# Spreading the look-ups of the next super-block over all eight steps of a graph-attention loop

## The chip, the cores and the metric

The kernel runs on one core of one Trainium2 chip. The metric is device time in microseconds (us), from the start to the end of one execution. A core has five engines that run their own instruction streams and meet only at semaphores: TensorE (PE in the profile, with PEld for its weight loads), VectorE (DVE), ScalarE (ACT), GpSimd (POOL) and SyncE (SP).

## What is computed

A graph-attention layer over 6,250 nodes and 100,000 edges sorted by source node, and after it a routed feed-forward block. The change touches only the edge part of the first layer:

```python
h = (x @ W).reshape(N, H, F)                  # H = 4 heads, F = 64
h_l = (a_l * h).sum(-1)
h_r = (a_r * h).sum(-1)
e = leaky_relu(h_l[row] + h_r[col], 0.2)      # one score per edge and head
m = segment_max(e, row)
ex = exp(e - m[row])
att = ex / segment_sum(ex, row)[row]
out = segment_sum(att[:, :, None] * h[col], row)
```

What follows it (layer norms, the gate, two chosen experts) is the same in both kernels.

## The kernel before

**Tiles, super-blocks, steps.** The edges are sorted by row on the chip and laid out in tiles of 128 edges. Rows of the graph fall into bins of 128, and a tile belongs to one bin. There are TILES = 832 tiles, in BLOCKS = 26 super-blocks of T = 32 tiles. A super-block is worked through in `window(k, u, ...)`, in STEPS = 8 steps of PER = 4 tiles. Each of PE, DVE and ACT has its own `window`, a loop body of two windows (u = 0, 1) in a `Fori`, and the last one or two windows written out after it.

**Gathers (POOL, L416).** For each tile one indirect DMA fetches 128 rows of 260 values (h and h_r of the edge's column node) from the table in HBM into `rows`. There are two buffers of 32 tiles. The gathers of super-block k + 2 come in four groups of GROUP = 8; each group first waits until PE has summed the eight tiles of super-block k that it overwrites (`s_sum`). All 832 gathers are issued one after the other from POOL's queue.

**Look-up of h_l (PE and ACT).** For the coming super-block n = k + 1 the row numbers are transposed on PE (`turn_ids`, L659) and copied by ACT (`copy_ids`, L500). Then, for each of eight steps j: `spread` broadcasts the row numbers of four tiles over all partitions with four small matmuls into one PSUM bank (L670); `onehots_t` turns them into transposed one-hots with two ACT operations (L509 Abs, L511 Relu); `look_up` multiplies these with the table of h_l, in four small matmuls (L680) whose bins are first loaded into PE registers. `spread` of step j + 1 waits for the Abs of step j, since both use the bank SPREAD, and `look_up` of step j waits for the Relu of step j. At the end ACT copies the result out (`copy_looked_up`, L526).

**Segment maxima (DVE and PE).** `turn_hr` (PE, L688) waits until all gathers of super-block n have landed; then follow `tile_ends`, `turn_ends`, `carries`, `turn_carries`, `segment_maxima`, `turn_highest`, `exponents`, handed to and fro between DVE and PE in steps 4 to 7, and last `weights` (ACT, L530 to L533), without which the next window can't start.

**Sums (PE, DVE, ACT).** In each step DVE multiplies the gathered rows by their weights (`weigh`, L1106, one step ahead); PE multiplies each tile by its one-hot in f32 (`sum_step`, L717, two records of the trace for each tile) into four PSUM banks in turn; DVE adds each result to the sum of its bin (`add_up`, L1122). A sum waits for the add that frees its bank, an add for the add before it. ACT makes the one-hots with `one_hot` (four Abs a step, L516, and one Relu, L520), for two steps at a time.

**Order before.** PE does all eight spreads and look-ups of super-block n in steps 0 to 3 of window k, two of each per step, between the halves of the sums, and ACT two `onehots_t` per step beside them. `look_up(n, 2q)` stands in the same step, right behind `spread(n, 2q)` and half of a step's sums. Steps 4 to 7 hold the hand-overs of the segment maxima.

Of the kernel before, what the change touches and what calls it, by code (L numbers as in the profile page):

```python
# [14 lines left out]
P = 128  # L15
# [12 lines left out]
ds = bass.ds  # L28
# [13 lines left out]
def gat_moe_block(nc, x, src, dst, gat_w, a_l, a_r, w_r, b_r, w_1, b_1, w_2, b_2, gamma, beta, out):  # L42
# [50 lines left out]
    with ExitStack() as ctx:  # L93
# [225 lines left out]
        ids_at = 3 * P  # L319
# [125 lines left out]
        def _(act):  # L445
# [52 lines left out]
            def copy_ids(n, u):  # L498
                act.wait_ge(s_ids, n + 1)
                act.activation(ids_t[:, u, :], ps[:, 1, ids_at:ids_at + P // 2].bitcast(BF16), ACT.Copy, scale=STEEP).then_inc(s_idst, 1)  # L500
# [12 lines left out]
            def one_hot(batch, w):  # L513

                for t in range(BATCH):
                    act.activation(onehot[:, w, t, :], iota_1[:, :], ACT.Abs, scale=-1.0, bias=slot_s[:, ds(batch * BATCH + t, 1)]).then_inc(s_near, 1)  # L516
                for k in range(2):
                    act.wait_ge(s_near, (batch + 1) * BATCH - (1 - k) * PER)
                    half = onehot[:, w, k * PER:(k + 1) * PER, :].rearrange("p t n -> p (t n)")
                    act.activation(half, half, ACT.Relu, scale=-1.0, bias=ones[:, 0:1]).then_inc(s_onehot, 1)  # L520
# [21 lines left out]
            one_hot(0, 0)  # L542
# [3 lines left out]
            copy_looked_up(0, at_start=True)  # L546
            weights(0, 0)

            def window(k, u, gathered):
# [22 lines left out]
            window(BLOCKS - 2, 0, None)  # L572
            for q in range(0, STEPS - 2, 2):
                k = BLOCKS - 1
                act.wait_ge(s_sum, k * T + q * PER)
                one_hot(k * (STEPS // 2) + q // 2 + 1, (q // 2 + 1) % 2)
# [34 lines left out]
        def _(pe):  # L611
# [46 lines left out]
            def turn_ids(n):  # L658
                pe.transpose(ps[:, 1, ids_at:ids_at + P // 2].bitcast(BF16), slot_b16[:, ds(n * T, T), :].rearrange("p t h -> p (t h)"),  # L659
                             ident_b[:, :]).then_inc(s_ids, 1)  # L660
# [50 lines left out]
            def sum_step(k, u, q, half=(0, PER)):  # L711
                if half[0] == 0:
                    pe.wait_ge(s_onehot, k * STEPS + q + 1)
                    pe.wait_ge(s_msg, k * STEPS + q + 1)
                for t in range(q * PER + half[0], q * PER + half[1]):
                    pe.wait_ge(s_add, k * T + t + 1)
                    pe.matmul(ps[:, 4 + t % 4, 0:HW], onehot[:, q // 2 % 2, t % BATCH, :], rows[:, u, t, :],  # L717
                              start=True, stop=True).then_inc(s_sum, 1)
# [3 lines left out]
            turn_ids(0)  # L722
# [15 lines left out]
            def window(k, u, gathered):  # L738
                n = k + 1
                spread_factor(k)  # L740
# [14 lines left out]
                sum_step(k, u, 4, (0, PER // 2))  # L755
                look_up(n, 7)
                sum_step(k, u, 4, (PER // 2, PER))
                turn_ends(n)
                sum_step(k, u, 5)
                turn_carries(n)  # L760
                sum_step(k, u, 6)
                turn_highest(n)
                sum_step(k, u, 7)

            with pe.Fori(0, BLOCKS // 2 - 1) as i:
                for u in range(2):
                    window(i * 2 + u, u, (i + 1 + u) * 16 * T)
            window(BLOCKS - 2, 0, BLOCKS // 2 * 16 * T)
            window(BLOCKS - 1, 1, None)
# [66 lines left out]
        def _(dve):  # L836
# [271 lines left out]
            def rescale(k, b):  # L1108
# [4 lines left out]
                dve.wait_ge(s_add, k * T + 4)  # L1113
# [3 lines left out]
            def add_up(k, q, bins):  # L1117
                for t, b in zip(range(q * PER, (q + 1) * PER), bins):
                    dve.wait_ge(s_sum, k * T + t + 1)
                    dve.wait_ge(s_add, k * T + t + 4)  # L1120
# [4 lines left out]
            dve.sem_inc(s_add, 4)  # L1125
# [61 lines left out]
            dve.wait_ge(s_add, TILES + 4)  # L1187
# [159 lines left out]
```

## Time and profile before

| what | value |
|---|---|
| time, median of 3 runs | 1934.47 us (1932.30 to 1939.68) |
| the profiled execution | 1937.12 us, of which its span 1935.1 us |
| before the first window | 0 to 358 us |
| the 26 windows | 358 to 1448 us |
| after them (division, layer norms, experts) | 1448 to 1935 us |
| granted TensorE clock, mean over the span | 0.83 |

Durations below are of the one profiled execution. Times are us from the start of its span unless "ns" stands beside them. In a row of the timeline the bracket at the end is the idle time of the engine ahead of the instruction, and what ended it. A granted clock of 1 is TensorE's upper level, 2.4 GHz, and one of 0.5 its lower, 1.2 GHz.

### The profile page before, as it was taken

The numbers are of one execution on the slowest core, as the hardware profiler recorded it, in microseconds if no ns is written. First come the engines' busy times: TensorE is split into PE (matmuls) and PEld (weight loads), VectorE is DVE, ScalarE is ACT, GpSimd is POOL, SyncE is SP. The second block draws the span as 40 slices with busy tenths as digits, with TensorE's granted clock in tenths as the row PEclk, the third lists the DMA queues.
The fourth block names the chain that finished last, engine by engine and source line by source line (L and its number), as shares of the span: only waits on it lengthen the run. The fifth ranks groups of instructions, "written<-read, shape, count | busy, mean of one in ns | idle before, by whom it ended". The sixth has DMA issues, their size and how long they took to land.

```text
span 1935.1 us, 26266 instructions
## 1 busy us (share of the span) xinstructions
PE 1287.7 (67%) x5460; PEld 866.8 (45%) x5461; DVE 1288.5 (67%) x2920; ACT 950.3 (49%) x2210; POOL 839.9 (43%) x868
## 2 busy tenths in 40 slices
PE   0046763476767677676767767666760569999997
PEld 0024441244444454444445544444530236666675
DVE  8988886467777666777666777776687415445545
ACT  7723436456566666656666665666630012222221
POOL 0000006777777777777777777777405000000000
PEclk9997766668788878778787787888795779999999
DMA  5001102343333333333333333333803010000000
GB/s 166 0 17 39 42 31 73 107 108 106 107 104 103 105 101 99 100 102 103 100 102 102 99 102 100 102 104 103 73 7 127 0 49 22 11 22 22 11 22 24
DMA packets 71393, 140.93 MB, mean 73 GB/s; under 512 B 17032, under 2 KB 43974, under 8 KB 71366
## 3 DMA queue, kind: packets, MB, share of 16 engines
q0 software_dynamic: 39936, 110.81, 22.6%
q1 hardware_dynamic: 31430, 29.82, 4.7%
q8 instruction: 10, 0.16, 0.0%
q14 instruction: 17, 0.14, 0.0%
HBM read 127.51 MB, written 13.06 MB: 73 GB/s over the span
## 4 chain that ended last, share of the span: by engine, by line
issue 33%; PE 23%; DVE 19%; ACT 18%; POOL 4%; DVEq 2%; ACTq 1%; DMA 0%; POOLq 0%
PE ps L717 10%; ACT arena_b L516 5%; ACT arena_b L509 5%; DVE arena_a L1122 4%; PE ps L629 4%; ACT arena_b L511 4%; PE ps L680 4%; DVE arena_a L947 3%; PE ps L670 3%; DVE arena_a L948 3%; POOL rows_x L416 2%; ACT arena_b L520 2%; DVE rows_x L1106 1%; DVE arena_a L908 1%; POOL arena_a L433 1%
## 5 line engine op out<-in xcount | busy, mean ns | idle before, releaser
L416 POOL DMA_INDIRECT rows_x<-h_table,idx x832 | 799.0, 960 | 586.9 <-issue 538.9
L717 PE MATMUL ps<-rows_x,arena_b 128*128 128x260 f32 x1664 | 592.0, 498 | 68.5 <-DVE rows_x L1106 49.5
L1122 DVE TENSOR_TENSOR arena_a<-arena_a,ps 128x260 f32 x832 | 350.8, 422 | 288.8 <-PE ps L717 218.9
L717 PEld LDWEIGHTS ps<-rows_x,arena_b 128*128 128x128 f32 x1664 | 369.0, 244 | 153.1 <-issue 62.2
L1106 DVE TENSOR_TENSOR rows_x<-rows_x,ps 128x1024 f32<-128x1024 f32 x208 | 251.4, 1219 | 12.0 <-ACT rows_x L531 0.7
L516 ACT ACTIVATE arena_b<-iota,slot_s 128x128 f32<-128x128 f32 x832 | 253.5, 387 | 11.5 <-PE ps L717 11.5
L509 ACT ACTIVATE arena_b<-ps,minus_n 128x512 bf16<-128x512 f32 x208 | 142.2, 684 | 171.2 <-PE ps L670 171.2
L680 PE MATMUL ps<-hl_parts,arena_b 128*128 x832 | 115.1, 184 | 140.4 <-ACT arena_b L511 140.3
L437 POOL TENSOR_TENSOR r<-ve,half_col 128x4 f32<-128x4 f32 (+1 forms) x13 | 12.7, 977 | 438.1 <-DVE ve L1292 438.1
L598 ACT ACTIVATE arena_a<-ps,b_sb 128x512 f32<-128x512 f32 (+1 forms) x104 | 68.9, 663 | 257.2 <-PE ps L810 256.9
L680 PEld LDWEIGHTS ps<-hl_parts,arena_b 128*128 128x128 bf16 x832 | 82.1, 99 | 248.5 <-issue 231.8
L810 PE MATMUL ps<-arena_a,arena_b 128*128 128x512 f32 (+1 forms) x416 | 173.3, 574 | 1.3 <-ACT arena_a L593 1.2
L819 PE MATMUL ps<-arena_b,arena_a 128*128 128x256 f32 x784 | 172.7, 381 | 0.5 <-ACT arena_a L598 0.5
L819 PEld LDWEIGHTS ps<-arena_b,arena_a 128*128 128x128 f32 x784 | 147.9, 190 | 21.9 <-ACT arena_a L598 0.7
L511 ACT ACTIVATE arena_b<-arena_b,ones 128x512 bf16<-128x512 bf16 x208 | 150.0, 721 | 6.7
L520 ACT ACTIVATE arena_b<-arena_b,ones 128x512 f32<-128x512 f32 x208 | 137.1, 706 | 0.0
L1287 DVE TENSOR_TENSOR arena_b<-ps,arena_a 128x256 f32<-128x256 f32 x49 | 20.8, 424 | 150.9 <-PE ps L819 150.9
L810 PEld LDWEIGHTS ps<-arena_a,arena_b 128*128 128x128 f32 x416 | 77.6, 192 | 90.1 <-issue 87.2
L530 ACT ACTIVATE ps<-arena_b 128x128 f32<-128x128 f32 x26 | 7.3, 281 | 209.8 <-DVE arena_b L1098 209.8
L670 PE MATMUL ps<-ids_t,ident_b 128*128 128x128 bf16 x832 | 100.8, 259 | 9.1 <-ACT ids_t L500 8.3
L947 DVE TENSOR_TENSOR arena_a<-arena_a 128x512 f32<-128x512 f32 (+1 forms) x161 | 99.6, 618 | 5.9 <-DVE arena_a L948 1.1
L629 PE MATMUL ps<-wx,arena_b 128*128 128x264 f32 x200 | 82.9, 554 | 28.9 <-ACT arena_b L488 28.9
(246 smaller groups left out, 1289.8 us busy)
## 6 DMA issues: line engine op xcount, KB each, us to landing
rows_x<-h_table,idx POOLq DMA_INDIRECT x832
h_table<-arena_b SPq DMA_DIRECT2D x50, 130.0 KB, 1.9
rows_x<-in_x_dram SPq DMA_DIRECT2D x1, 6144.0 KB
out_dram<-arena_b SPq DMA_DIRECT2D x12, 512.0 KB, 2.8
rows_x<-in_x_dram SPq DMA_DIRECT2D x1, 4864.0 KB
arena_b<-in_L_ffn_W_dram SPq DMA_DIRECT2D x4, 512.0 KB, 5.3
rows_x<-in_x_dram SPq DMA_DIRECT2D x1, 1280.0 KB, 6.1
arena_a<-in_src_dram SPq DMA_DIRECT2D x1, 390.5 KB, 3.1
```

The source lines that it names most:

```text
L416: pool.indirect_dma_start(out=rows[:, u, t, :], out_offset=None, in_=h_table, in_offset=bass.IndirectOffsetOnAxis(ap=idx[:, u, t:t + 1], a ...
L509: act.activation(half, ps[:, SPREAD, :], ACT.Abs, scale=1.0 / STEEP, bias=minus_n[:, 0:1]).then_inc(s_abs, 1)
L511: act.activation(half, half, ACT.Relu, scale=-1.0, bias=ones[:, 0:1]).then_inc(s_oht, 1)
L516: act.activation(onehot[:, w, t, :], iota_1[:, :], ACT.Abs, scale=-1.0, bias=slot_s[:, ds(batch * BATCH + t, 1)]).then_inc(s_near, 1)
L520: act.activation(half, half, ACT.Relu, scale=-1.0, bias=ones[:, 0:1]).then_inc(s_onehot, 1)
L629: last = pe.matmul(ps[:, 6 + u, 0:HW + H], xh_t[:, u, k, :], wx[:, k, :], start=(k == 0), stop=(k == KD - 1))
L680: last = pe.matmul(ps[:, 1, t * 3 * H:(t + 1) * 3 * H], onehot_t[:, j % 2, t % PER, :], hl_parts[:, ds(b, 1), :, :].rearrange("p o s h -> ...
L717: pe.matmul(ps[:, 4 + t % 4, 0:HW], onehot[:, q // 2 % 2, t % BATCH, :], rows[:, u, t, :], start=True, stop=True).then_inc(s_sum, 1)
L810: last = pe.matmul(ps[:, 2 + f % 2, 0:n * P], w1_sb[:, f // 4, k, f % 4 * P:(f % 4 + 1) * P], u_t[:, k, 0:n * P], start=(k == 0), stop=(k ...
L819: last = pe.matmul(ps[:, 4 + b, 0:D], act_t[:, u, f, b * P:(b + 1) * P], w2_sb[:, f // 4, f % 4, :], start=(f == 0), stop=(f == 7))
L1106: dve.tensor_tensor(v[:, :, :, 0:FH], v[:, :, :, 0:FH], w.to_broadcast([P, PER, H, FH]), ALU.mult).then_inc(s_msg, 1)
L1122: dve.tensor_tensor(where, where, ps[:, 4 + t % 4, 0:HW], ALU.add).then_inc(s_add, 1)
```

## The change

The look-ups of super-block n = k + 1 no longer all stand in steps 0 to 3 of window k. One spread, one `onehots_t` and one look-up stand in each step: steps 0 to 3 of window k hold the second half for n, steps 4 to 7 the first half for n + 1. A look-up comes one step behind its spread, so that in each step PE does half of the sums, the look-up of the step before, the spread of this step, and the other half of the sums. `turn_ids(n + 1)` and `copy_ids(n + 1)` move into step 4, `turn_ids` gets a wait on `s_abs`, and its result goes to the bank SPREAD. The hand-overs `turn_ends`, `turn_carries` and `turn_highest` keep their places at the head of steps 5 to 7. `one_hot` makes the one-hots of one step, two steps ahead, in every step, behind `onehots_t`, and waits for DVE's adds (`s_add`) where it waited for PE's sums (`s_sum`); the start value of `s_add` goes from 4 to 8, with the other waits on it moved so that they mean what they meant. In step 7 `weights` stands behind `onehots_t(n + 1, 3)`. Ahead of the first window, half of the look-ups for super-block 1 are added, and the one-hots of two steps stand behind the look-ups for super-block 0. The gathers aren't touched.

```diff
 act:
-            def one_hot(batch, w):
-                for t in range(BATCH):
-                    act.activation(onehot[:, w, t, :], iota_1[:, :], ACT.Abs, ...).then_inc(s_near, 1)
-                for k in range(2):
...
+            def one_hot(step, q):
+                half = onehot[:, q // 2 % 2, q % 2 * PER:(q % 2 + 1) * PER, :]
+                for t in range(PER):
+                    act.activation(half[:, t, :], iota_1[:, :], ACT.Abs, ...).then_inc(s_near, 1)
+                act.wait_ge(s_near, (step + 1) * PER)
+                half = half.rearrange("p t n -> p (t n)")
+                act.activation(half, half, ACT.Relu, scale=-1.0, bias=ones[:, 0:1]).then_inc(s_onehot, 1)
...
-            one_hot(0, 0)
             copy_ids(0, 0)
             for j in range(STEPS):
                 onehots_t(0, j, at_start=True)
             copy_looked_up(0, at_start=True)
+            copy_ids(1, 1)
+            for q in range(2):
+                one_hot(q, q)
+            for j in range(STEPS // 2):
+                onehots_t(1, j)
             weights(0, 0)
...
-                    if q == 0:
-                        copy_ids(n, 1 - u)
-                    if q % 2 == 0:
-                        if q or gathered is not None:
-                            act.wait_ge(s_sum, k * T + q * PER)
-                        one_hot(k * (STEPS // 2) + q // 2 + 1, (q // 2 + 1) % 2)
-                    if q < 4:
-                        onehots_t(n, 2 * q)
-                        onehots_t(n, 2 * q + 1)
-                    if q == 4:
-                        copy_looked_up(n)
-                weights(n, 1 - u)
+                    if q < STEPS // 2:
+                        onehots_t(n, q + STEPS // 2)
+                    elif q == STEPS // 2:
+                        if gathered is not None:
+                            copy_ids(n + 1, u)
+                        copy_looked_up(n)
+                    if q >= STEPS // 2 and gathered is not None:
+                        onehots_t(n + 1, q - STEPS // 2)
+                    if q == STEPS - 1:
+                        weights(n, 1 - u)
+                    act.wait_ge(s_add, k * T + (q + 1) * PER)
+                    one_hot(k * STEPS + q + 2, (q + 2) % STEPS)
...
 pe:
+                if not at_start:
+                    pe.wait_ge(s_abs, n * STEPS)
...
+            turn_ids(1)
+            for j in range(STEPS // 2):
+                spread(1, 1, j)
+                if j:
+                    look_up(1, j - 1)
             turn_hr(0, 0, 16 * T, at_start=True)
...
-                turn_ids(n)
-                for q in range(4):
-                    sum_step(k, u, q, (0, PER // 2))
-                    if q:
-                        look_up(n, 2 * q - 1)
-                    spread(n, 1 - u, 2 * q)
-                    sum_step(k, u, q, (PER // 2, PER))
-                    look_up(n, 2 * q)
-                    spread(n, 1 - u, 2 * q + 1)
-                turn_hr(n, 1 - u, gathered)
...
+                for q in range(STEPS):
+                    if q == half:
+                        turn_hr(n, 1 - u, gathered)
+                    elif q == half + 1:
+                        turn_ends(n)
+                    elif q == half + 2:
+                        turn_carries(n)
+                    elif q == half + 3:
+                        turn_highest(n)
+                    sum_step(k, u, q, (0, PER // 2))
+                    if q < half:
+                        look_up(n, half + q - 1)
+                        spread(n, 1 - u, half + q)
+                    elif q == half:
+                        look_up(n, STEPS - 1)
+                        if more:
+                            turn_ids(n + 1)
+                    elif more:
+                        look_up(n + 1, q - half - 1)
+                        spread(n + 1, u, q - half)
                     sum_step(k, u, q, (PER // 2, PER))
+                    if q == half and more:
+                        spread(n + 1, u, 0)
...
 dve:
-            dve.sem_inc(s_add, 4)
+            dve.sem_inc(s_add, 2 * PER)
```

## Rows read from the trace of the kernel before

**Rows 1.** Stages: two halves of a window, last window; busy us, clock

```profile
core 0: us, PE busy (x) PEld busy (x) DVE busy (x) ACT busy (x) POOL busy (x), PEclk, DMA share, GB/s
956.20:980.60 24.40, 17.29 (x97) 11.94 (x96) 14.40 (x28) 17.19 (x35) 17.02 (x18) 0.79 0.38 104
980.60:998.00 17.40, 11.96 (x48) 7.87 (x45) 14.89 (x39) 9.68 (x27) 13.21 (x14) 0.90 0.38 99
...
1420.00:1447.70 27.70, 20.57 (x64) 11.26 (x64) 22.07 (x42) 9.29 (x23) 0.00 (x0) 0.94 0.00 1
```

**Rows 2.** ACT by line, 600 to 1400 us: count, busy us, mean ns

```profile
L516 ACT ACTIVATE arena_b<-iota,slot_s 128x128 f32<-128x128 f32 x608 | 185.2, 387 | 0.0
L511 ACT ACTIVATE arena_b<-arena_b,ones 128x512 bf16<-128x512 bf16 x153 | 110.4, 721 | 4.9
L509 ACT ACTIVATE arena_b<-ps,minus_n 128x512 bf16<-128x512 f32 x153 | 104.6, 683 | 130.5 <-PE ps L670 130.5
L520 ACT ACTIVATE arena_b<-arena_b,ones 128x512 f32<-128x512 f32 x152 | 100.2, 706 | 0.0
```

**Rows 3.** Timeline, steps 0 to 3: start us, duration us, engine, line

```profile
965.00 0.55 PE L680 MATMUL ps<-hl_parts,arena_b 128*128 x4 [0.59 <-ACT arena_b L511]
...
965.83 0.69 ACT L509 ACTIVATE arena_b<-ps,minus_n 128x512 bf16<-128x512 f32 x1 [0.97 <-PE ps L670]
...
967.41 0.55 PE L680 MATMUL ps<-hl_parts,arena_b 128*128 x4 [0.69 <-ACT arena_b L511]
```

**Rows 4.** Timeline, step 3 on the lower clock, and POOL released by it

```profile
977.34 0.55 PE L680 MATMUL ps<-hl_parts,arena_b 128*128 x4
...
978.02 1.42 PEld L717 LDWEIGHTS ps<-rows_x,arena_b 128*128 128x128 f32 x4
...
979.95 0.55 PE L680 MATMUL ps<-hl_parts,arena_b 128*128 x4
...
980.83 0.94 POOL L416 DMA_INDIRECT rows_x<-h_table,idx  x1 [2.21 <-PE ps L717]
```

**Rows 5.** Timeline of DVE and ACT round the start of a window

```profile
957.33 2.34 DVE L1106 TENSOR_TENSOR rows_x<-rows_x,ps 128x1024 f32<-128x1024 f32 x2
...
960.85 0.99 DVE L1122 TENSOR_TENSOR arena_a<-arena_a,ps 128x260 f32 x2 [0.19 <-DVE arena_a L1115]
...
997.23 2.11 DVE L1122 TENSOR_TENSOR arena_a<-arena_a,ps 128x260 f32 x4
997.27 0.28 ACT L530 ACTIVATE ps<-arena_b 128x128 f32<-128x128 f32 x1 [7.51 <-DVE arena_b L1098]
```

**Rows 6.** All gathers: ns shortest, median, longest; idle time of POOL

```profile
L416 POOL DMA_INDIRECT rows_x<-h_table,idx x832: 940/946/3378, 300.0 to 1387.3; - x167
...
  issue: 538.9, 793
  PE ps L717: 48.0, 39
```

**Rows 7.** Timeline of POOL, gathers 64 and 832, the last

```profile
388.21 0.95 POOL L416 DMA_INDIRECT rows_x<-h_table,idx  x1 [0.30 <-issue]
...
1387.30 0.95 POOL L416 DMA_INDIRECT rows_x<-h_table,idx  x1 [0.30 <-issue]
```

**Rows 8.** Timeline of PE, turn_hr of super-blocks 0, 1 and 25

```profile
350.75 0.49 PE L688 MATMUL ps<-ident,rows_x 128*128 128x128 f32 x1 [18.52 <-DMA rows_x<-h_table,idx]
...
391.05 0.50 PE L688 MATMUL ps<-ident,rows_x 128*128 128x128 f32 x1 [7.44 <-DMA rows_x<-h_table,idx]
...
1400.27 0.39 PE L688 MATMUL ps<-ident,rows_x 128*128 128x128 f32 x1 [0.19 <-DMA rows_x<-h_table,idx]
```

**Rows 9.** Timeline of the last window and its end, DVE

```profile
1427.74 1.22 DVE L1106 TENSOR_TENSOR rows_x<-rows_x,ps 128x1024 f32<-128x1024 f32 x1
...
1431.19 1.22 DVE L1106 TENSOR_TENSOR rows_x<-rows_x,ps 128x1024 f32<-128x1024 f32 x1
...
1447.84 0.91 DVE L1188 MEMSET rows_x<- 128x1024 f32 x1 [0.28 <-DVE arena_a L1122]
```

More of the change, by code:

```diff
@@ L499, in copy_ids @@
                 act.wait_ge(s_ids, n + 1)
-                act.activation(ids_t[:, u, :], ps[:, 1, ids_at:ids_at + P // 2].bitcast(BF16), ACT.Copy, scale=STEEP).then_inc(s_idst, 1)
+                act.activation(ids_t[:, u, :], ps[:, SPREAD, 0:P // 2].bitcast(BF16), ACT.Copy, scale=STEEP).then_inc(s_idst, 1)
             def onehots_t(n, j, at_start=False):
@@ L511, in onehots_t @@
                 act.activation(half, half, ACT.Relu, scale=-1.0, bias=ones[:, 0:1]).then_inc(s_oht, 1)
-            def one_hot(batch, w):
-                for t in range(BATCH):
-                    act.activation(onehot[:, w, t, :], iota_1[:, :], ACT.Abs, scale=-1.0, bias=slot_s[:, ds(batch * BATCH + t, 1)]).then_inc(s_near, 1)
-                for k in range(2):
-                    act.wait_ge(s_near, (batch + 1) * BATCH - (1 - k) * PER)
-                    half = onehot[:, w, k * PER:(k + 1) * PER, :].rearrange("p t n -> p (t n)")
-                    act.activation(half, half, ACT.Relu, scale=-1.0, bias=ones[:, 0:1]).then_inc(s_onehot, 1)
+            def one_hot(step, q):
+                half = onehot[:, q // 2 % 2, q % 2 * PER:(q % 2 + 1) * PER, :]
+                for t in range(PER):
+                    act.activation(half[:, t, :], iota_1[:, :], ACT.Abs, scale=-1.0, bias=slot_s[:, ds(step * PER + t, 1)]).then_inc(s_near, 1)
+                act.wait_ge(s_near, (step + 1) * PER)
+                half = half.rearrange("p t n -> p (t n)")
+                act.activation(half, half, ACT.Relu, scale=-1.0, bias=ones[:, 0:1]).then_inc(s_onehot, 1)
             def copy_looked_up(n, at_start=False):
@@ L546, in _, with window @@
             copy_looked_up(0, at_start=True)
+            copy_ids(1, 1)
[3 more added lines that the diff above has]
+                onehots_t(1, j)
             weights(0, 0)
-            def window(k, u, gathered):
+            def window(k, u, gathered=None):
                 n = k + 1
@@ L571, in _ @@
                     window(i * 2 + u, u, i + 1)
[L572 to L576, printed above, removed]
+            window(BLOCKS - 2, 0)
+            for q in range(STEPS - 2):
+                act.wait_ge(s_add, (BLOCKS - 1) * T + (q + 1) * PER)
+                one_hot((BLOCKS - 1) * STEPS + q + 2, q + 2)
             act.wait_ge(s_x1, 1)
@@ L656, in _, with turn_ids @@
             PE_ = mybir.EngineType.PE
-            def turn_ids(n):
-                pe.transpose(ps[:, 1, ids_at:ids_at + P // 2].bitcast(BF16), slot_b16[:, ds(n * T, T), :].rearrange("p t h -> p (t h)"),
+            def turn_ids(n, at_start=False):
+                if not at_start:
+                    pe.wait_ge(s_abs, n * STEPS)
+                pe.transpose(ps[:, SPREAD, 0:P // 2].bitcast(BF16), slot_b16[:, ds(n * T, T), :].rearrange("p t h -> p (t h)"),
                              ident_b[:, :]).then_inc(s_ids, 1)
@@ L721, in _ @@
             pe.wait_ge(s_gid, 1)
-            turn_ids(0)
+            turn_ids(0, at_start=True)
             for k in range(0, TILES, 512):
@@ L736, in _, with window @@
             turn_highest(0)
-            def window(k, u, gathered):
+            def window(k, u, gathered, more):
                 n = k + 1
+                half = STEPS // 2
                 spread_factor(k)
@@ L744, in window @@
                     return
-                turn_ids(n)
-                for q in range(4):
-                    sum_step(k, u, q, (0, PER // 2))
-                    if q:
-                        look_up(n, 2 * q - 1)
-                    spread(n, 1 - u, 2 * q)
-                    sum_step(k, u, q, (PER // 2, PER))
-                    look_up(n, 2 * q)
-                    spread(n, 1 - u, 2 * q + 1)
-                turn_hr(n, 1 - u, gathered)
[L755 to L763, printed above, removed]
+                for q in range(STEPS):
[7 more added lines that the diff above has]
+                        turn_highest(n)
+                    sum_step(k, u, q, (0, PER // 2))
+                    if q < half:
[8 more added lines that the diff above has]
+                        spread(n + 1, u, q - half)
+                    sum_step(k, u, q, (PER // 2, PER))
+                    if q == half and more:
+                        spread(n + 1, u, 0)
             with pe.Fori(0, BLOCKS // 2 - 1) as i:
                 for u in range(2):
-                    window(i * 2 + u, u, (i + 1 + u) * 16 * T)
-            window(BLOCKS - 2, 0, BLOCKS // 2 * 16 * T)
-            window(BLOCKS - 1, 1, None)
+                    window(i * 2 + u, u, (i + 1 + u) * 16 * T, True)
+            window(BLOCKS - 2, 0, BLOCKS // 2 * 16 * T, False)
+            window(BLOCKS - 1, 1, None, False)
             pe.wait_ge(s_fill, 6)
```

9 lines of the change are left out of this document (4 added, 5 removed).

## The prediction

> **What bounds the kernel now.** I began with the page's 40 slices: the windows fill 358 to 1448 us, and no engine is near full there. Then the stages of two windows. A window falls into two halves at `turn_hr`: 24.4 us for steps 0 to 3, and 17.4 us for steps 4 to 7 [rows 1]. DVE is busy 14.4 of the first and 14.9 of the second: the second half is almost bound by DVE, the first is not. The timeline of the first half shows why. From one look-up to the next pass 2.41 us (965.00 to 967.41), and within it PE stands still 0.59 and 0.69 us for ACT's Relu while ACT stands still 0.97 us for PE's spread [rows 3]: one bank and two engines that wait for each other, twice a step. On TensorE's lower clock PE itself is the limit: 2.61 us from look-up to look-up (977.34 to 979.95) [rows 4].
>
> From `turn_hr(1)` at 391.05 to `turn_hr(25)` at 1400.27 pass 24 windows [rows 8], so a window takes 42.05 us. That is the chain through the engines, but beside it stands a second clock. POOL issues 32 gathers for each window, one by one. The median gather takes 0.946 us [rows 6], with 0.30 us of issue ahead of the next [rows 7]: 1.25 us, so 32 x 1.25 = 40.0 us a window. POOL's bar in the profile looks idle for a quarter of the time, but those 0.30 us are not idle time that could be used. Of the 42.05 us only about 2 are real waits. They read: idle until PE's sum, 48.0 us in 39 cases [rows 6]; less the usual 0.30 us in each, 48.0 - 39 x 0.30 = 36.3 us. One of them is the gather released at 980.83, by the sums of step 3 [rows 4], the end of the slow half. At the start the roles are the other way round: PE waits 18.52 and 7.44 us for the gathers of super-blocks 0 and 1 [rows 8]. At 1400.27 the row names the DMA for 0.19 us, but the last gather was issued at 1387.30 [rows 7], so there PE came late, not the gather.
>
> **The first half after the change.** It holds four spreads and look-ups where it held eight. The look-up now uses a one-hot that was begun a step earlier, so the waits of [rows 3] have a step of other work as cover. What ends last then?
> - DVE. The last window has no look-ups, and a step there takes 3.45 us (1427.74 to 1431.19) [rows 9]. The first step costs more: from the two weighs at 957.33 to the first add at 960.85 are 3.52 us [rows 5], then four adds, 3.45 - 1.22 = 2.2. Sum: 3.5 + 2.2 + 3 x 3.45 = 16.1 us.
> - ACT in a step: 0.68 + 0.72 for the look-up, at most 4 x 0.387 + 0.706 = 2.25 for the one-hots [rows 2], 3.65 in all, beside 3.45 of DVE. Over four steps that adds at most 0.8 us.
> - PE on its lower clock: 2.61 us with half of the sums in it, and 1.42 for the weight loads of the other half [rows 4], 4.03 us a step. With the 3.5 us of the start, 3.5 + 4 x 4.03 = 19.6 us. On the upper clock it stays under DVE.
>
> So the first half lies between 16.1 and 19.6 us; I take 17.5, since the granted clock is 0.79 of full speed there now [rows 1].
>
> **The second half after the change.** PE gets four spreads and three look-ups more and a `turn_ids`, ACT four times 1.4 = 5.6 us. By [rows 4] one group of look-up and spread costs PE 2.61 - 1.42 = 1.2 us. PE is busy 12.0 of 17.4 us there and ACT 9.7 [rows 1], so there is room: 5.4 and 7.7 us. DVE goes from one piece of work to the next and PE is up to four banks ahead of its adds. The cost on the path is thus between 0 and 4 x 1.2 = 4.8 us; I take 1.0, nearer to nothing, because DVE's 14.9 of 17.4 us are what a delay of PE must first get past.
>
> Three new queue positions belong here. `turn_ends` now stands on PE behind `spread(n+1, 0)`, which waits for ACT's `copy_ids`; `carries` on DVE waits for it, but DVE has four adds, a weigh and a reduction ahead of that. `weights` stands on ACT behind `onehots_t(n+1, 3)`, which waits for a spread behind PE's half step; the next `weigh` on DVE waits for `weights`. Now ACT begins `weights` at 997.27, while DVE works on its adds until 997.23 + 2.11 = 999.34 [rows 5], so some 1.4 us of delay are covered (ACT needs about 0.6 for the two exponentials); without that cover up to 1.4 us a window would show. And the wait of `one_hot` on DVE's adds of two steps before is met long before it is reached; queued behind it on ACT is only that one-hot, which PE needs two steps later. The number of gathers, POOL's order and their waits are as before; `place_targets` stays at the head of a window.
>
> The engine chain comes to 17.5 + 17.4 + 1.0 = 35.9 us, with ends at 16.1 + 17.4 = 33.5 and 19.6 + 17.4 + 4.8 = 41.8.
>
> **What is late next.** At 35.9 us the chain is shorter than POOL's 40.0. So a window will take 40.0 us, and PE will wait for the gathers at `turn_hr`, 4 us or so in each window. POOL itself should never wait again: from the `turn_hr` it holds up, group 2 of its gathers comes 20 us later and needs the sums of steps 4 and 5, which are some 10 us old by then. Of a chain made 6 us shorter only 2 us a window can be had.
>
> **The sum.** Without its waits POOL starts its last gather 36.3 us sooner, 1387.30 - 36.3 = 1351.0. Gather 64 started at 388.21 and `turn_hr(1)` followed at 391.05 [rows 7, 8], 2.84 us, so `turn_hr(25)` comes at 1353.8 in place of 1400.27: 46.5 us. By the median pitch (768 x 1.246 us from 388.21) the last gather would start at 1345.1, which makes it 52.3; I take the former, since it counts every long gather too. From there on (steps 4 to 7 of the window before last, and the last window: 1447.84 - 1400.27 = 47.6 us [rows 8, 9]) nothing is added; DVE will have finished its weigh while PE waits, which may give half a microsecond. What stands before the windows grows by four look-ups and the one-hots, at most 4 x 2.41 + 2 x 2.25 = 14.1 us on ACT, under the 18.52 us for which PE waits for the first gathers [rows 8]; were that cover gone, the 7.44 us of the next one would still take it. The two `one_hot` steps that ACT did first are the same work, moved.
>
> Sum: 46.5 + 0.5 = 47 us. The profiled execution's own 1937.12 us (span 1935.1 and 2.0 round it) becomes 1890; the median of the runs is 2.65 us (0.14%) below that execution, so 1934.5 - 47 = 1887.5 us.
>
> **A rule of the Trainium skill that speaks against it.** POOL's gathers are equally fast whether DVE is busy 14.4 of 24.4 us or 14.9 of 17.4: 17.02 / 18 and 13.21 / 14 give 0.946 and 0.944 us each [rows 1]. The Trainium skill's page "SBUF — State Buffer", section "Who interferes with whom", says that GpSimd and DVE share a pair of ports that one of them locks for a whole instruction, so that a DVE operation of certain kinds stops the writing of DMA descriptors. By that rule a DVE pressed into less time would slow the gathers; the trace does not show it. As a mechanism here: DVE's share would go from 29.3 / 41.8 to 29.3 / 40, 4.5% more. If the gather stretched in that proportion, 32 of them would take 41.8 us a window and only 24 x 0.25 = 6 us would be won: 1928.5. It decides from 0.06 us a gather on; the two halves differ by 0.002 the other way.
>
> **Rivals and chances.**
> - POOL becomes the bound, as worked out: 1887.5 (its own range 1882 to 1892, the ends being the two counts of the gathers and the spread of the runs, 0.2%). 0.78.
> - The chain shrinks less and stays between 40.0 and 42.05, say 41.0: PE on its lower clock after each wait, and part of the new groups on the path. 24 x 1.05 = 25 us less, 1909. For it speaks the 41.8 above with everything at its worst; against it, that DVE has work in store in the second half. 0.10.
> - No change: ACT and PE still wait for each other in step, now in all eight steps, and the first half stays near 22 us while the second grows to 20: 42 us, 1934. Against it: a look-up has a full step to get its one-hot. 0.04.
> - Slower: the second half pays the full 4.8 us, and the first half, with PE on the lower clock and ACT's one-hots in line behind the look-ups, only falls to 21. That makes 21 + 22.2 = 43.2 us, and 24 x 1.15 = 28 us more: 1962. The place is steps 5 to 7, where sums would come late behind look-up and spread; it decides from the point where the chain passes 42.05, that is when the first half loses less than the second gains. 0.05.
> - The gathers slow down, as in the paragraph above: 1928.5, within 0.5%. 0.03.
>
> A measurement of this kernel can tell about 0.5% (10 us) from no change. Faster by over 0.5%: 0.78 + 0.10 = 0.88. Within: 0.07. Slower: 0.05. For 8 in 10 the first case and a little of the second are enough: 1880 to 1903.
>
> **What will show it.** `turn_hr` (L688) should wait for the DMA in each window, 3 to 6 us, at a period of 40.0 us, and POOL's idle time until PE's sums should be gone, with the last gather starting near 1351. The waits of L680 for L511 should shrink to almost nothing, and DVE's idle time should gather at `tile_ends`. If POOL still waits for L717, the chain is the bound and the sum is wrong there; if it does not wait and a gather takes over 1.25 us, the gathers were slowed.

## The result, and the profile after

Over four runs of each kernel the median went from 1933.38 to 1903.07 us (1898.20 to 1905.34). The ratio is 0.983, with a 95% interval of 0.980 to 0.986: some 32 us won (27 to 38), where the prediction said 47. The profiled execution took 1903.24 us, 1901.1 of it its span. The kernel before differs by about 0.3% from chip to chip (1933 to 1940 us), so the kernels below are set against runs of the kernel before on the same chip, as ratios.

The code moved by some lines: the gather is L415 now, the sum on PE L721, the add L1136, `weigh` L1120, Abs and Relu of the look-up L508 and L510, `look_up` L684, `turn_hr` L692. First the gathers of the kernel after, which answer to [rows 6] (ns shortest, median and longest, first and last start, then what ended POOL's idle time in us and times), and POOL's waits from 400 to 1300 us (us in total, times, longest):

```profile
L415 POOL DMA_INDIRECT rows_x<-h_table,idx x832: 942/946/3377, 297.7 to 1350.6; - x167
...
  issue: 532.4, 779
  PE ps L721: 16.1, 53
```

```profile
POOL rows_x L415 <- issue: 203.8, 669, 0.3
POOL rows_x L415 <- PE ps L721: 14.6, 48, 0.3
```

In this stretch no wait of POOL is longer than 0.3 us, its ordinary gap between two gathers. The 36.3 us of real waits are gone, and the median gather is as long as before. Next, what `turn_hr` waits for in the whole run, PE's waits from 400 to 1300 us, and the same view of the kernel before:

```profile
  DMA rows_x<-h_table,idx: 336.2, 52
```

```profile
PE ps L692 <- DMA rows_x<-h_table,idx: 110.0, 22, 6.9
...
PE ps L684 <- ACT arena_b L510: 9.2, 18, 0.6
```

```profile
PE ps L680 <- ACT arena_b L511: 118.0, 122, 3.2
```

In every window PE now waits for the gathers at `turn_hr`, 5 us on average, and the waits of the look-up for ACT's Relu fell from 118.0 to 9.2 us. So the bound did change from the chain of engines to POOL. The 52 counts above hold each of the 26 `turn_hr` twice, for PE and PEld. What doesn't fit stands at the end of the windows: PE's timeline there (start us, duration us; in brackets the idle time ahead and what ended it), and POOL's last gather.

```profile
1313.26 0.50 PE L692 MATMUL ps<-ident,rows_x 128*128 128x128 f32 x1 [6.67 <-DMA rows_x<-h_table,idx]
...
1363.99 0.50 PE L692 MATMUL ps<-ident,rows_x 128*128 128x128 f32 x1 [16.68 <-DMA rows_x<-h_table,idx]
```

```profile
1350.59 0.94 POOL L415 DMA_INDIRECT rows_x<-h_table,idx  x1 [0.30 <-issue]
```

The last gather starts at 1350.59, but `turn_hr(25)` follows at 1363.99, 13.4 us later, not 2.84. The stretches round it (columns as in [rows 1]: length, busy time and count of PE, PEld, DVE, ACT and POOL, granted clock, DMA share, GB/s) tell what the DMA engines did, after and before:

```profile
1300.00:1320.00 20.00, 12.25 (x60) 8.02 (x58) 12.35 (x24) 11.37 (x26) 15.13 (x17) 0.74 0.39 106
1320.00:1340.00 20.00, 14.93 (x79) 10.37 (x79) 16.44 (x43) 15.05 (x35) 15.13 (x17) 0.83 0.91 84
1340.00:1360.00 20.00, 6.15 (x36) 4.11 (x35) 8.79 (x17) 9.67 (x21) 8.79 (x10) 0.74 1.01 82
1360.00:1380.00 20.00, 13.38 (x42) 9.16 (x42) 12.13 (x32) 6.15 (x16) 0.00 (x0) 0.67 0.14 12
```

```profile
1340.00:1360.00 20.00, 14.80 (x85) 10.47 (x84) 11.09 (x21) 13.34 (x25) 13.54 (x15) 0.79 0.38 93
1360.00:1380.00 20.00, 13.69 (x51) 9.50 (x52) 17.04 (x43) 11.70 (x35) 15.13 (x17) 0.81 0.97 82
1380.00:1400.00 20.00, 15.90 (x84) 10.69 (x83) 10.72 (x21) 13.48 (x25) 6.41 (x7) 0.68 0.97 79
```

In both kernels the DMA engines go from 0.38 or 0.39 of their time to nearly all of it some 30 us ahead of the last gather's start, and yet move fewer bytes a second. In the kernel before, the last gather landed by chance at the time at which the chain reached `turn_hr(25)`. The data say which gathers these are: of 832 tiles 807 hold edges, and the last 25, which start from 1350.59 - 24 x 1.25 = 1320.6 on, hold fillers alone. All their slots name one and the same spare row of the table, 128 times a gather.

### The profile page after: what moved, and what is told of

Read it like the earlier page. It is cut to its first block, busy times and chain, and to the rows that moved or that the text cites. A ratio compares the mean times of both kernels' runs of the same rounds, so it can differ in the third digit from the quotient of the medians.

```text
span 1901.1 us, 26662 instructions
## 1 busy us (share of the span) xinstructions
PE 1267.7 (67%) x5460; PEld 846.5 (45%) x5461; DVE 1289.6 (68%) x2920; ACT 964.1 (51%) x2210; POOL 841.6 (44%) x868
## 4 chain that ended last, share of the span: by engine, by line
issue 36%; PE 24%; DVE 18%; POOL 12%; DMA 4%; ACT 3%; DVEq 2%; ACTq 0%; POOLq 0%
PE ps L721 16%; POOL rows_x L415 10%; DMA rows_x<-h_table,idx 4%; DVE arena_a L1136 4%; DVE arena_a L961 3%; PE ps L631 3%; DVE arena_a L962 3%; PE ps L684 1%; PE ps L674 1%; DVE arena_a L922 1%; DVE rows_x L1120 1%; POOL arena_a L432 1%; DVEq L327 1%; PE ps L639 1%; DVE arena_b L1100 1%
## 5 line engine op out<-in xcount | busy, mean ns | idle before, releaser
L415 POOL DMA_INDIRECT rows_x<-h_table,idx x832 | 800.6, 962 | 548.5 <-issue 532.4
L721 PE MATMUL ps<-rows_x,arena_b 128*128 128x260 f32 x1664 | 608.5, 504 | 93.3 <-DVE arena_a L1136 48.9
L1136 DVE TENSOR_TENSOR arena_a<-arena_a,ps 128x260 f32 x832 | 351.1, 422 | 151.6 <-PE ps L721 65.9
L721 PEld LDWEIGHTS ps<-rows_x,arena_b 128*128 128x128 f32 x1664 | 364.1, 245 | 199.4 <-DVE arena_a L1136 97.5
L1120 DVE TENSOR_TENSOR rows_x<-rows_x,ps 128x1024 f32<-128x1024 f32 x208 | 252.4, 1219 | 43.6 <-issue 31.5
L516 ACT ACTIVATE arena_b<-iota,slot_s 128x128 f32<-128x128 f32 x832 | 262.5, 386 | 5.8 <-DVE arena_a L1136 5.8
L508 ACT ACTIVATE arena_b<-ps,minus_n 128x512 bf16<-128x512 f32 x208 | 141.8, 682 | 176.3 <-PE ps L674 175.6
L519 ACT ACTIVATE arena_b<-arena_b,ones 128x512 f32<-128x512 f32 x208 | 150.2, 722 | 6.7
L510 ACT ACTIVATE arena_b<-arena_b,ones 128x512 bf16<-128x512 bf16 x208 | 150.1, 721 | 6.7
L692 PE MATMUL ps<-ident,rows_x 128*128 128x128 f32 x26 | 12.7, 490 | 163.0 <-DMA rows_x<-h_table,idx 163.0
L684 PEld LDWEIGHTS ps<-hl_parts,arena_b 128*128 128x128 bf16 x832 | 75.7, 106 | 95.6 <-issue 75.6
L684 PE MATMUL ps<-hl_parts,arena_b 128*128 x832 | 92.5, 180 | 13.6 <-ACT arena_b L510 12.9
L639 PE MATMUL ps<-ident,arena_a 128*128 128x128 f32 x120 | 24.9, 365 | 111.7 <-DVEq L980 111.7
```

What stands on the lines that cost most here:

```text
L415: pool.indirect_dma_start(out=rows[:, u, t, :], out_offset=None, in_=h_table, in_offset=bass.IndirectOffsetOnAxis(ap=idx[:, u, t:t + 1], a ...
L508: act.activation(half, ps[:, SPREAD, :], ACT.Abs, scale=1.0 / STEEP, bias=minus_n[:, 0:1]).then_inc(s_abs, 1)
L516: act.activation(half[:, t, :], iota_1[:, :], ACT.Abs, scale=-1.0, bias=slot_s[:, ds(step * PER + t, 1)]).then_inc(s_near, 1)
L684: last = pe.matmul(ps[:, 1, t * 3 * H:(t + 1) * 3 * H], onehot_t[:, j % 2, t % PER, :], hl_parts[:, ds(b, 1), :, :].rearrange("p o s h -> ...
L1120: dve.tensor_tensor(v[:, :, :, 0:FH], v[:, :, :, 0:FH], w.to_broadcast([P, PER, H, FH]), ALU.mult).then_inc(s_msg, 1)
L1136: dve.tensor_tensor(where, where, ps[:, 4 + t % 4, 0:HW], ALU.add).then_inc(s_add, 1)
```

## The experiments

### The fillers get 128 different rows, in the kernel after

```diff
+            own.add(dve.tensor_scalar(spare_row[:, :], spare_at[:, :], float(SPARE), None, ALU.add))
...
-            link(dve.tensor_scalar(slot_d[:, :], slot_e, float(SPARE), None, ALU.min))
+            link(dve.tensor_scalar(slot_d[:, :], slot_e, spare_row[:, 0:1], None, ALU.min))
```

`spare_at` holds the partition's number, so the filler slots of a tile name 128 neighbouring spare rows. Line numbers are one or two higher than in the kernel after.

> The changed kernel, but a slot without an edge fetches row 6250 + p of the table (p is its partition) in place of row 6250 for all. The rows 6250 to 6377 hold the same values, so the output stays. Theory A (128 descriptors on one row are served slowly, and the 25 tiles at the end that hold no edge at all fetch only that row): from about 1320 us on the DMA share stays near 0.39 in place of 1.0, turn_hr of super-block 25 follows the last gather's start by 2.8 us in place of 13.4, and the time falls by 10 to 11 us, to about 1892. Theory B (the DMA engines are busy with something else at the end, such as code for what stands behind the loop): nothing moves, 1903.

Measured: 1889.16 us, ratio 0.975 (0.972 to 0.978). The gathers and `turn_hr` of this kernel, and its stretches:

```profile
L416 POOL DMA_INDIRECT rows_x<-h_table,idx x832: 942/947/3382, 292.6 to 1346.3; - x167
```

```profile
L693 PE MATMUL ps<-ident,rows_x x26: 404/497/509, 343.6 to 1349.1; 128*128 128x128 f32 x26
```

```profile
1320.00:1340.00 20.00, 16.21 (x84) 11.05 (x83) 16.69 (x36) 15.76 (x37) 15.20 (x16) 0.84 0.39 107
1340.00:1360.00 20.00, 10.30 (x46) 7.03 (x44) 12.56 (x30) 10.45 (x25) 5.68 (x6) 0.83 0.18 48
```

`turn_hr(25)` comes 2.8 us after the last gather's start, and the DMA share stays at 0.39 with 107 GB/s. The landing of the last gathers was slow because of the rows they name. By its ratio this kernel is 0.0253 x 1934.5 = 48.9 us below the kernel before, near the 47 that were predicted for the change. Part of that is luck: in its profiled execution the first gather starts at 292.6 us, against 297.7 in the kernel after and 300.0 before, and no run shows that the edit does this. The executions differ in that start by up to 8 us. Counted from the first gather to the end of the span, this kernel takes 1592.7 us, the kernel after 1603.4 and the kernel before 1635.1: 10.7 us for the fillers, as much as the landing lost, and 42.4 for both.

### The same fillers in the kernel before

The same two lines, in the kernel before.

> The same edit in the kernel before. Theory A: the slow gathers were there too, from about 1360 us on, but PE reached the last turn_hr only 0.19 us before they had landed, so that the cover was just enough: DMA share back to 0.38, time within 1 us of 1933. If the slow gathers also cost time before, it falls by as much as in the changed kernel, 10 us.

Measured: 1940.00 us beside 1940.11, ratio 1.000 (0.997 to 1.002). Its stretches from 1340 to 1400 us show what the fillers no longer do, and below them stands what its `turn_hr` waited for in the whole run (us in total, times, PE and PEld counted apart):

```profile
1360.00:1380.00 20.00, 12.48 (x49) 8.40 (x49) 17.13 (x42) 11.86 (x35) 15.18 (x16) 0.89 0.38 100
1380.00:1400.00 20.00, 15.40 (x82) 10.90 (x83) 11.36 (x22) 13.60 (x27) 7.57 (x8) 0.76 0.21 60
```

```profile
  DMA rows_x<-h_table,idx: 52.2, 4
```

The four are `turn_hr(0)` and `turn_hr(1)`: at `turn_hr(25)` nothing waits for the DMA any more, where the kernel before waited 0.19 us. The slow gathers were there before, and cost nothing, since the chain needed as long. The change uncovered them.

### Half of the gathers, after and before

To see the chain of engines without POOL, every second gather of a group is left out from the third super-block on, and the waits that count landed gathers are set to match (not shown).

```diff
-                for t in range(g * GROUP, (g + 1) * GROUP):
+                for t in range(g * GROUP, (g + 1) * GROUP, by):
...
-                        gather(i * 2 + u + 2, u, g, i + 2)
+                        gather(i * 2 + u + 2, u, g, i + 2, by=2)
```

> The changed kernel, but from the third super-block on POOL fetches only every second tile (the other tiles keep old rows, so that part of the sums is left out). POOL then needs 20 us a window. My theory (POOL's 40.0 us bound the window, the chain through the engines takes about 36): period of turn_hr 35.9 us (33.5 to 38), time about 1903 - 24 x 4.1 - 11 = 1794 us. Rival (the chain itself is at 40, the agreement with POOL is chance): period 40, time 1892 to 1903.

> The same omission in the kernel before. My theory (its chain of 42.05 us is the bound and POOL only waits for it): period 42.0 us, time 1930 to 1933, POOL's waits longer. Rival (POOL and the chain hold each other up, so that the chain alone is shorter): period 40 or less, time under 1900.

Measured, one run each: after 1786.99 us, before 1940.90. Here are `turn_hr(1)` and the line of all `turn_hr` (ns shortest, median and longest, first and last start), of the kernel after and of the kernel before:

```profile
389.33 0.50 PE L692 MATMUL ps<-ident,rows_x 128*128 128x128 f32 x1 [16.65 <-DMA rows_x<-h_table,idx]
...
L692 PE MATMUL ps<-ident,rows_x x26: 272/273/502, 349.1 to 1245.0; 128*128 128x128 f32 x26
```

```profile
389.33 0.50 PE L688 MATMUL ps<-ident,rows_x 128*128 128x128 f32 x1 [7.22 <-DMA rows_x<-h_table,idx]
...
L688 PE MATMUL ps<-ident,rows_x x26: 338/345/497, 349.1 to 1401.6; 128*128 128x128 f32 x26
```

From `turn_hr(1)` to `turn_hr(25)` the kernel after takes (1245.00 - 389.33) / 24 = 35.65 us a window, the kernel before (1401.55 - 389.33) / 24 = 42.18, as with all its gathers. So the chain before was bound by itself, and the change took 6.5 us a window off it, of which POOL lets 2 be had. What bounds the shorter chain stands in DVE's waits, of the half-gather kernel after (600 to 1200 us, 17 windows) and of the kernel before (400 to 1300 us, 21 windows), us in total, times, longest:

```profile
DVE rows_x L1120 <- issue: 20.6, 8, 2.7
...
DVE arena_a L1136 <- PE ps L721: 3.8, 10, 0.9
```

```profile
DVE arena_a L1122 <- PE ps L717: 180.3, 178, 3.3
```

Before, DVE waited 8 us in each window for PE's sums. After, it waits for hardly anything: of 35.65 us a window 29.3 are DVE's own work, 1.3 a stop that is not a wait for data, and some 5 small gaps, nearly all of 0.3 us or less. Eight times in 17 windows, once for each pass of its loop body of two windows, DVE stands 2.6 us ahead of `weigh` with nothing in the profile that releases it. Four halves of windows in a row show the price (first line to `turn_hr`, second from there on, then again):

```profile
943.26:960.56 17.30, 13.02 (x67) 9.26 (x67) 12.33 (x23) 12.31 (x29) 7.25 (x8) 0.80 0.21 55
960.56:980.42 19.86, 15.31 (x74) 10.13 (x72) 16.98 (x44) 15.04 (x35) 8.13 (x9) 0.83 0.23 61
980.42:994.74 14.32, 11.58 (x66) 7.67 (x67) 12.15 (x22) 12.28 (x29) 6.98 (x8) 1.00 0.24 58
994.74:1014.61 19.87, 15.40 (x75) 10.21 (x73) 17.04 (x44) 15.05 (x35) 8.44 (x10) 0.83 0.24 66
```

The two first halves differ by 3.0 us with the same work. A granted clock of 0.80 in the one and 1.00 in the other (1 being 2.4 GHz) looks like the reason. DVE's timeline in the first of them names another:

```profile
947.66 1.22 DVE L1120 TENSOR_TENSOR rows_x<-rows_x,ps 128x1024 f32<-128x1024 f32 x1 [2.61 <-issue]
```

```profile
943.26:947.00 3.74, 2.08 (x15) 1.68 (x16) 1.63 (x3) 1.91 (x6) 2.83 (x4) 0.99 0.27 76
947.00:951.00 4.00, 2.24 (x5) 1.31 (x5) 2.74 (x6) 3.30 (x7) 0.64 (x1) 0.50 0.26 69
```

That stop, from 945.05 on, is most of the difference. The clock is still at 0.99 up to 947 us and falls to 0.50 only then, in and behind the stop, and no add of DVE waits for PE in this half: the lower clock followed the stop, and no cost of its own can be seen.

### The look-up back in the step of its spread

One of the two parts of the change undone, on the half-gather kernel: `look_up` no longer comes one step behind.

```diff
                     if q < half:
-                        look_up(n, half + q - 1)
                         spread(n, 1 - u, half + q)
...
+                    if q < half:
+                        look_up(n, half + q)
+                    elif more:
+                        look_up(n + 1, q - half)
```

> The changed kernel without the one step that a look-up lies behind its spread: each look-up stands at the end of its own step. Only every second tile is fetched from the third super-block on (that part of the sums is left out), so that the chain through the engines shows and not POOL. My theory: half a step's sums cover most of ACT's 1.4 us, PE waits up to 0.5 us for the Relu in each step, and DVE has work in store: period of turn_hr 36.5 us (35.6 to 38) against 35.65 without this edit, time 1787 + 24 x 0.9 = 1808. Rival (that step is what makes the chain shorter): period 40 or more, time over 1890.

Measured: 1807.93 us, a period of (1267.70 - 388.84) / 24 = 36.62 us. PE waits in look-ups for ACT's Relu again, 64.2 us in 96 cases from 600 to 1200 us, but no more than 0.8 at a time. With one-hots made step by step, the lag is worth 1.0 us a window; without it the chain still stays below POOL's 40.

### One-hots again for two steps at a time

The other part undone, also with half of the gathers.

```diff
+                    if q % 2 == 0:
+                        if q:
+                            act.wait_ge(s_sum, k * T + q * PER)
...
+                        one_hot(k * STEPS + q + 2, (q + 2) % STEPS)
+                        one_hot(k * STEPS + q + 3, (q + 3) % STEPS)
...
-                    act.wait_ge(s_add, k * T + (q + 1) * PER)
-                    one_hot(k * STEPS + q + 2, (q + 2) % STEPS)
```

> The changed kernel with one_hot as it was before: for two steps at a time, at the head of every second step on ACT, behind PE's sums. Every second tile is fetched (that part of the sums is left out). My theory: 3.8 us of one-hots ahead of onehots_t hold the next spread up in every second step, as the 3.2 us in the kernel before: period 37 us (36 to 39), time 1787 + 24 x 1.35 = 1819. Rival (ACT has enough time of its own): 35.65 us, 1787.

Measured: 1783.95 us, a period of 35.71 us, the same as with one step at a time (35.65). I had expected 1819: that the 3.8 us of two steps' one-hots on ACT would hold up a look-up, 1.3 us a window. They don't, as long as the look-up comes one step later. With the lag in place, this part brings nothing.

### Both parts undone, the spreading alone kept

All gathers, look-ups spread over eight steps, but in the step of their spread and with one-hots in pairs.

> The changed kernel, all gathers, with two parts of the change undone: look-ups in the step of their spread, and one-hots for two steps at a time. What is left is that the look-ups are spread over eight steps, half of them half a super-block ahead. My theory: the chain is then about 36.7 us (36.62 with the first of the two undone, 35.71 with the second), still under POOL's 40.1, so that nothing is lost: ratio to the kernel before 0.983 within 0.003, POOL waits for PE's sums as little as in the changed kernel. Rival (both parts together lengthen the chain past 40.1): ratio 0.99 or more and POOL waiting.

Beside it the kernel after ran again on the same chip:

> The changed kernel itself beside it, on the same chip and against the same runs of the kernel before, since these differ by 0.3% from chip to chip: ratio 0.983 within 0.003.

Measured: 1912.05 us beside 1940.14, ratio 0.987 (0.985 to 0.990), with a period of (1326.97 - 386.16) / 23 = 40.90 us up to `turn_hr(24)`; the kernel after gave 1904.28 us, ratio 0.982 (0.979 to 0.985), with a period of (1313.26 - 388.98) / 23 = 40.19 us over the same windows in its first profile. I had added up the two parts to a chain of 36.7, and POOL would then have hidden it. In truth the chain passes POOL, if only just. This is what `turn_hr` waited for in the whole run, and what POOL waited for from 400 to 1350 us:

```profile
  DMA rows_x<-h_table,idx: 47.9, 8
```

```profile
POOL rows_x L415 <- issue: 226.5, 719, 1.9
POOL rows_x L415 <- PE ps L726: 12.3, 31, 1.3
```

Only four of the 26 `turn_hr` wait for the gathers, where in the kernel after all of them do, and POOL stands longer than its usual 0.30 us again, up to 1.9, though the profile does not name what it waits for there. Neither the theory nor the rival came out whole: the rival's ratio was 0.99 or more. The timeline shows how the chain grew (ACT and PE, one step; L679 is the spread here, L689 the look-up, L516 and L519 the one-hots of the sums):

```profile
908.44 0.39 PE L679 MATMUL ps<-ids_t,ident_b 128*128 128x128 bf16 x4
...
908.54 1.26 ACT L516 ACTIVATE arena_b<-iota,slot_s 128x128 f32<-128x128 f32 x4
...
909.83 0.72 ACT L519 ACTIVATE arena_b<-arena_b,ones 128x512 f32<-128x512 f32 x1
910.46 0.67 ACT L508 ACTIVATE arena_b<-ps,minus_n 128x512 bf16<-128x512 f32 x1
...
911.16 0.72 ACT L510 ACTIVATE arena_b<-arena_b,ones 128x512 bf16<-128x512 bf16 x1
...
912.02 0.56 PE L689 MATMUL ps<-hl_parts,arena_b 128*128 x4 [2.26 <-ACT arena_b L510]
```

The spread is done at 908.83, but ACT is still in the second set of one-hots until 910.5; Abs and Relu come behind it, and PE stands 2.26 us ahead of its look-up, with the next step's sums queued behind it. From 600 to 1300 us such waits of PE add up as follows, here and in the kernel after:

```profile
PE ps L689 <- ACT arena_b L510: 97.6, 106, 2.3
```

```profile
PE ps L684 <- ACT arena_b L510: 7.2, 14, 0.6
```

So the two parts stand in for each other: either one alone keeps the chain near 36 us, and without both it is 41. The 36 were measured with half of the gathers and the 41 with all of them; no run has both parts undone with half of the gathers. That the gathers themselves do not lengthen the chain is shown only for the kernel before (42.18 us with half, 42.05 with all).

### The start value of the adds' semaphore back at 4

DVE's stop of 2.6 us is no part of the change as it was described. What the change did to DVE is only the start value of `s_add`, 8 for 4. DVE's loop body grew by eight instructions with it, all register arithmetic (338 to 346 in the program as built). This kernel goes back to 4, with the waits moved accordingly (two edits of several are shown), and half of the gathers.

```diff
-            dve.sem_inc(s_add, 2 * PER)
+            dve.sem_inc(s_add, 4)
...
-                    act.wait_ge(s_add, k * T + (q + 1) * PER)
+                    act.wait_ge(s_add, k * T + max(q, 1) * PER)
```

> The changed kernel with the start value of s_add back at 4 (ACT's first wait of a window made one step stricter), which takes the eight register instructions out of DVE's loop that the value 8 had put in; every second tile is fetched (that part of the sums is left out). Theory: with them DVE's loop no longer stays loaded, and DVE stands still for 2.7 us in each pass, of two windows, ahead of L1120 with nothing to wait for: without them that idle time and the 55 instruction packets are gone, the period of turn_hr falls by 1.3 us to 34.3, time 1787 - 31 = 1756. Rival (another engine's loop is what is fetched, or the gap has another cause): packets 72, gap and 1787 stay.

> The changed kernel with all gathers, fillers on rows of their own (as in e1_fillers_after), and s_add starting at 4. My theory: DVE's 2.8 us in each pass lie under POOL's 40.0 us a window, so that nothing is won over e1_fillers_after: ratio to the kernel before 0.9747 within 0.003, some 1889. Rival (they are on the path): 12 x 2.8 = 34 us less, 1856, ratio 0.957.

Measured: 1759.83 us with half of the gathers, a period of 34.78 us, 0.87 us less than with 8, where 1.3 had been expected; and with all gathers and the spread-out fillers 1891.42, ratio 0.975 (0.972 to 0.979), no different from 0.975 without it. The page's line of instruction transfers (packets, MB, share) for the kernel after, and for the kernel with 4:

```profile
q14 instruction: 72, 0.59, 0.1%
```

```profile
q14 instruction: 17, 0.14, 0.0%
```

With 8 the profile shows 55 more packets, 0.45 MB over the 12 passes of the loop: DVE's code is fetched anew in each pass. Every kernel here whose DVE loop has the longer body shows 72 packets and every one with the shorter body 17, whatever the loops of ACT and PE hold, so that it is DVE's code. With 4, as before the change, DVE never waits for "issue" ahead of `weigh`. The Trainium skill's page "Runtime: NRT & Kernel Launch", section "Instruction fetch mechanics", says that most engines hold code in two blocks of 256 instructions (PE has more), and that a taken branch to a block that is no longer held makes the engine wait for a transfer. That agrees with the packets and the stop, but which border the eight instructions crossed no run here shows. At a window bound by POOL the stop is hidden; with POOL out of the way it costs.

## Why the prediction was right, and where it was not

**The bound after the change** was right. POOL's pitch of 40.0 us sets the windows ((1349.1 - 383.91) / 24 = 40.22 in the kernel with spread-out fillers), its waits are gone, the last gather starts at 1350.59 where 1351.0 was forecast, and `turn_hr` waits 5 us in each window for the DMA.

**The chain** was forecast at 35.9 us and measured at 35.65, but its two terms were both wrong, and that their sum came so near is luck. The first half was to take 17.5 us, taken between DVE's 16.1 and PE's 19.6 on the lower clock; it takes 14.3, or 17.3 with the stop of DVE, 15.8 on average. The second half was to take 18.4 and takes 19.9. The border between them is PE's `turn_hr`, and PE gets there ahead of DVE's adds now: of DVE's 29.3 us of work in a window, which [rows 1] show split 14.40 and 14.89, 12.2 lie ahead of the border and 17.0 behind it. A sum by halves was the wrong one. DVE's 29.3 us of work and its small gaps, in the whole window, were the term to take; PE's lower clock, for which the 17.5 allowed, was not seen to cost anything.

**POOL's gathers** weren't slowed. The median is 946 ns before and after, and from the first to the last gather pass 1350.59 - 297.7 = 1052.9 us where the forecast had 1051.0. The rule of the Trainium skill that speaks of the shared ports (page "SBUF — State Buffer", section "Who interferes with whom") was rightly given a small chance: DVE does its 29.3 us of work in 40.2 us instead of 42.05, and the median gather does not show it.

**The step that failed** is the landing of the last gather: 2.84 us, taken from gather 64, measured 13.4. I wrote of 1400.27 [rows 8] "the row names the DMA for 0.19 us, but the last gather was issued at 1387.30 [rows 7], so there PE came late, not the gather". The row was right. The gather landed 13.0 us after its issue there too, and I took the distance in time for proof against it, where it was the finding. The column that would have told it is the DMA share: 0.38 in [rows 1], it is 0.97 from 1360 to 1400 us. I read it in the middle of the run and not at its end, though the page of the kernel before shows it too, in its row of 40 slices of 48.4 us (busy tenths):

```profile
DMA  5001102343333333333333333333803010000000
```

The 8 is the slice from 1355 to 1403 us, the end of the gathers. The size follows from the rows, as an estimate: 128 x 260 x 4 bytes = 133,120 bytes at 82 GB/s are 1.62 us a gather, 0.37 more than POOL's 1.25, and 25 x 0.37 = 9.3 us of the 10.6 that were lost.

**The accounts**: a span of 1888.1 us was forecast and 1901.1 measured. Of these 13.0 us, 10.6 are the landing. POOL comes to -0.4: it started 2.3 us sooner, and its gathers took 1.9 longer. From `turn_hr(25)` to the end of the windows, at 1412.70, pass 48.7 us where 47.1 was forecast, 1.6 more. Behind the windows it is 1.1 more, for which no run shows a reason. Together 12.9. The 1.6 look like the price of PE's long wait: the granted clock is 0.67 from 1360 to 1380 us, and the first sums behind the wait take 1.94 and 2.08 us for four records, against 1.10 just ahead of it. But with the fillers spread out, where PE waits less than half as long, they take the same (first the kernel after, behind its wait of 16.68 us, then this one):

```profile
1364.28 1.94 PE L721 MATMUL ps<-rows_x,arena_b 128*128 128x260 f32 x4
...
1366.17 2.08 PE L721 MATMUL ps<-rows_x,arena_b 128*128 128x260 f32 x4
```

```profile
1349.06 0.51 PE L693 MATMUL ps<-ident,rows_x 128*128 128x128 f32 x1 [7.03 <-DMA rows_x<-h_table,idx]
1349.36 1.94 PE L722 MATMUL ps<-rows_x,arena_b 128*128 128x260 f32 x4
...
1351.25 2.08 PE L722 MATMUL ps<-rows_x,arena_b 128*128 128x260 f32 x4
```

That kernel takes 48.4 us for the stretch, and the kernel before with the same fillers, where PE does not wait there at all, 48.3. So the longer wait accounts for some 0.3 us; where the rest of the 1.6 comes from stays open.

The median of the runs, 1903.07 us, lies at the upper edge of the 1880 to 1903 that were given, and outside the 1882 to 1892 of the first case, POOL as the bound. The mechanism was right and the saving two thirds of the forecast: what was missing is the landing.

**The rivals.** None came true: the period is POOL's, so the chain didn't stay between 40 and 42; the waits in step didn't come back in eight steps. But the experiment that keeps the spreading alone shows that this rival was nearer than its 0.04 said: with neither the lag nor the one-hots by single steps the period is 40.9 us, and PE waits for the Relu again. In the step shown, ACT's one-hots are the cause and not the bank that spread and Abs share; that it is so in all steps was not tested.

**The experiments' own misses** were mainly about what two parts do together: I expected the single-step one-hots to be worth 1.3 us a window beside the lag (they were worth 0.06), and the two parts to add up to a chain of 36.7 (it came to 40.9). The start value of 4 was worth 0.87 us a window and not 1.3.

## What to carry to other kernels

Where a change takes the chain below a second clock such as the pitch of a queue, forecast by that clock, and then ask what lies at its end: the last transfers come into sight, and their price is read from the last ones, not from those in the middle of the run. Here filler indices that all name one row made a gather slower than one of many rows; give them different rows. Of two measures against the same wait each may seem to be worth little when it alone is undone, so undo both before you call either useless.

## What the runs showed of the hardware that I had not expected

In these kernels gathers of 128 times the same row of 1,040 bytes keep the 16 DMA engines busy all the time at 82 GB/s, while gathers of different rows move 107 GB/s at a share of 0.39. Where in the memory or the engines the rows queue up was not tried.

Eight more instructions in a loop body of 338 made DVE fetch its code in every pass, for a stop of 2.6 to 3.2 us that the profile names "issue". It came with a change of a semaphore's start value and of the waits on it, and nothing in the diff tells of it.
